# An embedding and interaction tower with two samples in each pair matmul, twelve one-hot tables in place of nine, and 26 unused matmuls

**Profile.** The page is one execution under the profiler, slowest core; times in us unless marked ns, Lnnn a source line. Parts: engine busy times, 40 slices in busy tenths (PEclk is TensorE's granted clock), DMA queues, the critical chain, the costliest instruction groups (busy, mean ns, idle before and its releaser), DMA issues.

```text
span 127.1 us, 3559 instructions
## 1 busy us (share of the span) xinstructions
PE 104.5 (82%) x1444; PEld 86.7 (68%) x1444; DVE 65.1 (51%) x148; ACT 75.5 (59%) x156; POOL 79.8 (63%) x72
## 2 busy tenths in 40 slices
PE   0004999999999998992599999998999894999992
PEld 0003776646556885471589999997999773998890
DVE  4106797596698592929403698920246320066211
ACT  4036697596698999929046666287167736355111
POOL 1878888888888888888777887878787720000000
PEclk9999999999999999999559999999999999599999
DMA  2996478576486999742121202112121210000000
GB/s 54 244 237 180 150 218 234 156 209 231 136 231 206 260 246 229 249 133 92 41 67 44 67 26 67 41 41 67 41 67 46 62 41 0 5 5 5 0 0 1
DMA packets 6218, 14.08 MB, mean 111 GB/s; under 512 B 1963, under 2 KB 2387, under 8 KB 6056
## 3 DMA queue, kind: packets, MB, share of 16 engines
q1 hardware_dynamic: 4028, 9.41, 26.5%
q0 software_dynamic: 2176, 4.46, 12.7%
HBM read 13.87 MB, written 0.00 MB: 109 GB/s over the span
## 4 chain that ended last, share of the span: by engine, by line
PE 43%; DMA 31%; DVE 10%; SPq 6%; issue 5%; ACT 4%; DVEq 0%; ACTq 0%
PE gram L335 23%; DMA ids_bc<-ids_onehot_dram 19%; PE gram L348 12%; DMA rows<-w_second_dram 11%; PE layer L361 4%; DVE onehot L537 3%; PE turned L316 3%; DVE z L555 2%; DVE table_lo L540 2%; ACT z L461 2%; SPq L239 2%; SPq L240 2%; PE layer L370 1%; ACT feats_b L454 1%; DVE feats_a L546 1%
## 5 line engine op out<-in xcount | busy, mean ns | idle before, releaser
L278 POOL DMA_INDIRECT rows<-tbl_dram,ids_sb x68 | 79.6, 1171 | 22.8 <-issue 20.4
L301 PE MATMUL gram<-onehot,table_hi 125*128 125x512 f32 x72 | 24.2, 461 | 12.2 <-DVE onehot L537 11.3
L537 DVE TENSOR_SCALAR onehot<-ids_bc,const_sb 125x512 fp32r<-125x512 int32 x54 | 23.0, 493 | 17.5 <-DMA ids_bc<-ids_onehot_dram 17.5
L555 DVE COPY_PREDICATED z<-mask_sb,gram 27x128 f32<-27x128 int32 (+1 forms) x64 | 17.8, 278 | 21.2 <-ACT z L461 19.9
L301 PEld LDWEIGHTS gram<-onehot,table_hi 125*128 125x128 f32 x72 | 13.8, 200 | 20.2 <-DVE onehot L537 17.1
L461 ACT ACTIVATE z<-gram 27x128 f32<-27x128 f32 (+1 forms) x64 | 16.3, 255 | 18.3 <-PE gram L335 17.7
L305 PE MATMUL gram<-onehot,table_lo 125*128 125x512 f32 x72 | 19.0, 407 | 0.8 <-DVE table_lo L540 0.8
L435 ACT ACTIVATE distance<-ids_bc,const_sb 125x512 f32<-125x512 int32 x18 | 12.1, 722 | 9.4 <-DMA ids_bc<-ids_onehot_dram 7.4
L305 PEld LDWEIGHTS gram<-onehot,table_lo 125*128 125x128 f32 x72 | 13.3, 192 | 6.4 <-DVE table_lo L540 3.7
L335 PE MATMUL gram<-feats_a 128*27 128x27 f32 x512 | 14.1, 193 | 3.1 <-DVE feats_b L546 3.1
L335 PEld LDWEIGHTS gram<-feats_a 128*27 128x27 f32 x512 | 13.7, 110 | 3.9 <-DVE feats_b L546 3.3
(11 more groups left out here) (21 smaller groups left out, 53.1 us busy)
## 6 DMA issues: line engine op xcount, KB each, us to landing
table_raw<-small_tables_dram SPq DMA_DIRECT2D x9, 448.0 KB
ids_bc<-ids_onehot_dram SPq DMA_DIRECT2D x9, 250.0 KB
rows<-tbl_dram,ids_sb POOLq DMA_INDIRECT x68, 5.1
w<-w_first_dram SPq DMA_DIRECT2D x1, 1024.0 KB
w_sb<-w_dram SPq DMA_DIRECT2D x1, 512.0 KB, 13.1
table_raw<-small_tables_dram SPq DMA_DIRECT2D x9, 52.0 KB
fixed_t<-dense_t_dram SPq DMA_DIRECT2D x1, 256.0 KB, 14.5
rows<-w_second_dram SPq DMA_DIRECT2D x1, 128.0 KB
```

What stands on the lines that cost most here:

```text
L278: pool.indirect_dma_start(rows[:, t, n, :], None, tables[f], bass.IndirectOffsetOnAxis(ap=ids_sb[:, t, n:n + 1], axis=0),).then_inc(rows_l ...
L301: pe.matmul(gram[:, b, :], table_hi[:, b, c, :], onehot[:, b, c, :], start=(c == 0), stop=False)
L537: dve.tensor_scalar(onehot[:, b, c, :], ids_bc[:, b, :], row_id[:, c:c + 1], None, ALU.is_equal).then_inc(dve_onehot[b], 1)
L555: last = dve.copy_predicated(z_view(t, q, j), mask, column_view(t, q, j, 0))
```

**Timings so far.**

- median of 3 runs: 130.96 us (129.99 to 131.86)
- profiled execution, span: 127.1 us
- TensorE matmul busy: 104.5 us (82%)
- VectorE, ScalarE, GpSimd busy: 65.1, 75.5, 79.8 us
- chain that ended last: PE 43%, DMA 31%, DVE 10%, SP queue 6%, issue 5%, ACT 4%

**Computes.**

```python
e = jnp.stack([tbl_0[ids[:, 0]], ..., tbl_25[ids[:, 25]]], axis=1)   # 512 samples, 26 tables, 128 values
combined = concatenate([dense[:, None, :], e], axis=1)               # 27 vectors a sample
interactions = einsum('bfd,bgd->bfg', combined, combined)
z = concatenate([dense, interactions[:, iu, ju]], axis=1)            # the 351 pairs above the diagonal
h = jnp.concatenate([z, r_dense_output], axis=1)
h = jnp.maximum(h @ W_top1 + b_top1, 0.0)                            # 607 -> 512
h = jnp.maximum(h @ W_top2 + b_top2, 0.0)                            # 512 -> 256
y = h @ W_top3                                                       # 256 -> 1
```

**Patch.** Three tables of 1,250 rows join the one-hot lookups, with 10 chunks each; 14 tables are left to GpSimd. The chunks are of 128 rows (the tables are padded with zeros outside the timed program). The ids are 16-bit and stay in SBUF for all twelve tables, loaded in four groups. The one-hot matrices go through a ring of 16 chunks, the loops are unrolled, the low part is split in pieces of two chunks, and each chunk's high and low matmul stand together. VectorE copies the turned rows of tiles 0 and 1, and adds the two halves of the first layer's weights in four pieces.

`feats` has 32 places a sample in place of 27, and one pair matmul takes two samples (64 columns loaded, 54 moved), alternating between the two halves of the partitions; of its output the two diagonal blocks are used. The pairs of one tile now take all four banks of `gram`, so `pairs(t)` waits for the merge of tile t-1. `turned` is one bank in place of two. The second and third layer of a tile are no longer taken apart. `keep_busy` adds 12, 4 and 10 matmuls of 128x128 whose results nothing reads, ahead of `pairs(1)`, `pairs(3)` and `first_layer(3)`.

```diff
+SMALL = [f for f in range(TABLES) if ROWS[f] == 1000]
+MEDIUM = [f for f in range(TABLES) if ROWS[f] == 1250]
+ONEHOT = SMALL + MEDIUM[:3]
+K = len(ONEHOT)
+CHUNKS = [8 if f in SMALL else 10 for f in ONEHOT]
+ACT_CHUNKS = [2 if f in SMALL else 3 for f in ONEHOT]
+RING = 16
+IDS_GROUPS = [(0, 1), (1, 4), (4, 8), (8, 12)]
...
-UNIT_SAMPLES = 2 * PER_BANK
+UNIT_SAMPLES = P // UNITS
+TWO = 2 * SLOTS
...
+        def two_samples(t, strip, i):
+
+            first = (2 * UNIT_SAMPLES * strip + 2 * i) * STRIP
+            return feats[t % 2][:, first:first + 2 * STRIP]
...
+            def load_table(i):
+
+                if i >= BUFFERS:
+                    sp.wait_ge(lo_done, FIRST_LO[i - BUFFERS + 1])
+                sp.dma_start(table_raw[:, i % BUFFERS, 0:CHUNKS[i], :], small_tables[i]
+                             ).then_inc(table_loaded[i % BUFFERS], 16)
+
+            def load_ids(g):
+                first, end = IDS_GROUPS[g]
+                ids = ids_onehot[first:end, :].unsqueeze(0).to_broadcast([P, end - first, BATCH])
+                sp.dma_start(ids_bc[:, first:end, :], ids).then_inc(ids_bc_loaded[g], 16)
...
+
+            load_table(1)
+            load_table(2)
+            load_ids(1)
+            load_table(3)
+            load_ids(2)
+            load_table(4)
+            load_ids(3)
+            load_table(5)
+            load_w1(0)
+            load_table(6)
+            load_w1(1)
+            load_table(7)
+            load_w1(2)
             sp.wait_ge(w1_more_cleared, 1)
             for strip, kts in DENSE_STRIPS:
                 sp.dma_start(w1_more[strip, kts, :], w1_second[strip, kts, :]).then_inc(w1_loaded, 16)
+            load_table(8)
+            load_w1(3)
...
+            def product(i):
+
...
+                    pe.matmul(gram[:, bank, :], table_hi[:, b, c, :], onehot[:, place, :],
                               start=(c == 0), stop=False)
-                pe.wait_ge(lo_done[b], v + 2)
-                for c in range(CHUNKS):
-                    last = pe.matmul(gram[:, b, :], table_lo[:, b, c, :], onehot[:, b, c, :],
-                                     start=False, stop=(c == CHUNKS - 1))
-                last.then_inc(product_done[b], 1)
+                    if c % LO_CHUNKS == 0:
+                        pe.wait_ge(lo_done, FIRST_LO[i] + c // LO_CHUNKS + 1)
+                    pe.matmul(gram[:, bank, :], table_lo[:, b, c, :], onehot[:, place, :],
+                              start=False, stop=(c == CHUNKS[i] - 1)).then_inc(chunk_used, 1)
...
+                    if n:
+                        pe.wait_ge(turned_read, n)
                     for k, f in enumerate(GROUPS[g]):
-                        last = pe.transpose(turned[n % 2][:, k, :], rows[:, t, GATHERED.index(f), :], identity)
+                        last = pe.transpose(turned[:, k, :], rows[:, t, GATHERED.index(f), :], identity)
...
+            def keep_busy(bank, times):
+                for _ in range(times):
+                    pe.matmul(bank, identity, const_sb[:, 0:P], start=True, stop=True)
+
+            def pairs(t):
+                pe.wait_ge(feats_fixed, (t + 1) * len(FIXED_PIECES))
+                pe.wait_ge(feats_gaps, 2)
                 pe.wait_ge(turned_read, (t + 1) * len(GROUPS))
+                if t == 0:
+                    pe.wait_ge(product_copied, K)
                 else:
+                for i in range(UNIT_SAMPLES):
+                    k, column = divmod(i, PER_BANK)
+                    for strip in range(STRIPS):
+                        last = pe.matmul(
+                            gram[2 * STRIP * strip:2 * STRIP * (strip + 1), k, column * TWO:(column + 1) * TWO],
+                            two_samples(t, strip, i),
+                            two_samples(t, strip, i).rearrange("p (b f) -> p b f", b=2)[:, :, 0:SLOTS],
+                            start=True, stop=True)
+                        if i == UNIT_SAMPLES - 1:
+                            last.then_inc(gram_strip, 1)
+
...
-            with pe.Fori(0, ROUNDS - 1) as v:
-                for b in range(BUFFERS):
-                    product(v, b)
             pe.wait_ge(consts_loaded, 16)
+            for i in range(0, 5):
+                product(i)
             transposes(0, [0, 1])
-            product(ROUNDS - 1, 0)
+            product(5)
             transposes(0, [2, 3])
-            product(ROUNDS - 1, 1)
-            transposes(0, [4])
-            product(ROUNDS - 1, 2)
-            transposes(1, [0, 1, 2])
-            pairs(0, [0])
-            transposes(1, [3, 4])
-            pairs(0, [1, 2, 3])
+            product(6)
+            product(7)
+            transposes(1, [0])
+            product(8)
+            product(9)
+            transposes(1, [1])
+            product(10)
+            transposes(1, [2])
+            product(11)
+            pairs(0)
+            transposes(1, [3])
+            keep_busy(layer1_out(0), 12)
             pairs(1)
             first_layer(0)
             transposes(2, [0, 1])
             second_layer(0)
-            transposes(2, [2, 3])
+            transposes(2, [2])
             third_layer(0)
-            transposes(2, [4])
+            transposes(2, [3])
+            pairs(2)
             first_layer(1)
-            pairs(2, [0, 1], interleaved=True)
-            second_layer(1, [0, 1])
-            pairs(2, [2, 3])
-            second_layer(1, [2, 3])
             transposes(3, [0, 1])
+            second_layer(1)
+            transposes(3, [2])
+            third_layer(1)
             first_layer(2)
-            third_layer(1)
-            transposes(3, [2, 3, 4])
+            transposes(3, [3])
+            pe.wait_ge(turned_read, TILES * len(GROUPS))
+            keep_busy(turned[:, 0, :], 4)
             pairs(3)
             second_layer(2)
-            first_layer(3, [0, 1])
             third_layer(2)
-            first_layer(3, [2, 3])
+            keep_busy(turned[:, 0, :], 10)
+            first_layer(3)
             second_layer(3)
             third_layer(3)
...
+            split_first(0)
+            split_first(1)
+            make_onehot(0)
+            split(1)
+            for i in range(1, K):
+                if i + 1 < K:
+                    split(i + 1)
+                make_onehot(i)
+                copy_product(i - 1)
+            copy_product(K - 1)
             act.wait_ge(params_loaded, 16)
-            copy_columns(0, [0])
-            copy_turned(1, [3, 4])
-            copy_columns(0, [1, 2, 3])
+            act.wait_ge(w1_summed, W1_PIECES)
+            copy_columns(0)
             copy_columns(1)
+            copy_turned(2, [0, 1])
...
-            copy_turned(2, [0, 1])
+            copy_turned(2, [2])
             relu_2(0)
-            copy_turned(2, [2, 3])
+            copy_turned(2, [3])
             copy_y(0)
-            copy_turned(2, [4])
+            copy_columns(2)
+            copy_turned(3, [0, 1])
             relu_1(1)
-            copy_columns(2)
             relu_2(1)
-            copy_turned(3, [0, 1])
+            copy_turned(3, [2])
+            copy_y(1)
             relu_1(2)
-            copy_y(1)
-            copy_turned(3, [2, 3, 4])
+            copy_turned(3, [3])
             copy_columns(3)
             relu_2(2)
-            relu_1(3, [0])
             copy_y(2)
-            relu_1(3, [2])
+            relu_1(3)
             relu_2(3)
...
+            for b in range(2):
+                gaps = feats[b][:, :].rearrange("p (s f) -> p s f", f=STRIP)[:, :, SLOTS:STRIP]
+                dve.memset(gaps, 0.0).then_inc(feats_gaps, 1)
...
+            def split_and_onehot(i):
+
+                if i in GROUP_OF:
+                    dve.wait_ge(ids_bc_loaded[GROUP_OF[i]], 16)
+                pieces = CHUNKS[i] // LO_CHUNKS
+                for c in range(DVE_CHUNKS[i]):
+                    compare(i, c)
+                    if c == 0 and i:
+                        dve.wait_ge(hi_done, i + 2)
+                    if c == 0 and i >= BUFFERS:
+                        dve.wait_ge(chunk_used, FIRST_CHUNK[i - BUFFERS + 1])
+                    if not i and c * LO_CHUNKS % (CHUNKS[0] // 2) == 0 and c < pieces:
+                        dve.wait_ge(hi_done, c * LO_CHUNKS // (CHUNKS[0] // 2) + 1)
+                    if c < pieces:
+                        subtract(i, c)
...
+            for i in range(0, 6):
+                split_and_onehot(i)
+            copy_turned(0, [0, 1])
+            split_and_onehot(6)
+            copy_turned(0, [2, 3])
+            split_and_onehot(7)
+            split_and_onehot(8)
+            copy_turned(1, [0])
+            dve.wait_ge(w1_loaded, 16 * (W1_PIECES + len(DENSE_STRIPS)))
+            split_and_onehot(9)
+            sum_w1(0)
+            sum_w1(1)
+            split_and_onehot(10)
+            copy_turned(1, [1])
+            sum_w1(2)
+            split_and_onehot(11)
+            copy_turned(1, [2])
+            sum_w1(3)
...
```

(134 more changed lines are left out.)

234 lines of the change are left out of this document (93 added, 141 removed).

**Predicted.** VectorE's work was taken to set the lookups, and copies and merges behind each tile to hold up the next pairs: 64 + 70 = 134 us of span, 7 more than before, so about 137 us against 130.96, between 128 and 142.

**Outcome.** Slower: a run takes 21.8% more time than it did.

The changed kernel takes 159.13 us (median of 4 runs, 158.95 to 160.31) where the kernel before took 131.41 beside it: a ratio of 1.2185, with a 95% interval of 1.2094 to 1.2276. Executions of one kernel can lie a few per cent apart, so the ratios use the faster group of each kernel alone, while the medians in microseconds are over all. The forecast was 137 us, with a range up to 142. The direction was right and the size was not.

What follows compares the result with a forecast made beforehand.

Steps and rivals of the forecast that it cites:

- the lookups: First stage, up to the first pair matmul: VectorE 54 us from a start near 6, pairs begin at about 64.
- the pairs and layers: Second stage, from the first pair matmul to the end: 70 us, where it took 65 before.
- as before: Second stage: tile 2's pairs start 28 us after tile 0's, the same as in the kernel before.
- from tile 2 to tile 3: Second stage, between the pairs of these two tiles: 20 us in place of 16.5.
- from there to the end: Second stage, from tile 3 to the end: 22 us in place of 20.
- The way to the other side: 16-bit compares faster, lookups end at 58 us; clock held up, second stage 62; time 124 us; faster 0.15.
- TensorE's saving: Pair matmuls: a two-sample tile takes 3.6 us where it took about 7; some 13 us of TensorE work go.
- the end of a tile: Behind a tile's pairs: four copies of 1.06 and one merge of 1.19, 5.4 us; 2.3 stood open before.
- A half clock after the longer waits could add some: TensorE in the second stage: a half clock after longer waits could add time; no size given.
- the ten unused matmuls: With the third layer of tile 2, ahead of the last first layer: tile 3 to end 22 us, not 20.

**Why the prediction was wrong in size.**

It gave the lookups 64 us and the pairs and layers 70; the trace shows 67.7 and 89.3. Of the 19.3 missed behind the lookups, 10.1 lie between the first pairs of tile 0 and those of tile 2 (38.1 in place of 28, "as before"), 4.6 from tile 2 to tile 3 (24.6 in place of 20) and 4.6 from there to the end (26.6 in place of 22). The forecast's sum itself is sound but for a rounding: 6.9 us more than 130.96 are 137.9 and not 137.

**The lookup stage: nearly right.** It was to be set by VectorE, with 31 us of compares, 16 of splits and 7 of other work, from a start at 6. In the trace the compares advance by 0.40 us and the splits by 0.33, so 30 and 17. The way to the other side, that compares of 16-bit ids run faster, did not come: they advance as with 32 bits. The turned copies and weight sums took 9.7 in place of 7, and the first compare began at 7.4. The pairs began 5.7 us later than before. That VectorE sets this time is read from its busy time (60.5 of 67.7 us); a run with nine tables in place of twelve took 12.7 us from VectorE and started the pairs only 2.7 us sooner, with turned rows and a lower clock in the way, so it isn't shown by experiment.

**TensorE's saving: right, and worth nothing.** A tile of two-sample pairs was put at 3.6 us and took 3.94 at the full clock, where the one-sample form, put back in the changed kernel, took 6.97. With the writes to z put in runs, the changed kernel took 150.8 us; with the one-sample matmuls, two sets of banks and writes in runs put back it took 152.2. So the 3 us a tile came to about nothing. That they went into the wait for copies that can only start behind the whole tile, in one set of banks, is read from the traces: no run has two-sample pairs with two sets.

**The merges: the term that was mis-sized.** The forecast priced the end of a tile at four copies of 1.06 and one merge of 1.19, 5.4 us. By the rows of before, the last merge alone stood open, because the others ran level with the copies. But two samples a matmul put neighbouring samples in different blocks of the output, so they are written to every second place of z. A merge of 27x128 went from 294 to 436 ns by that alone, the sixteen merges of a tile took 6.7 us in place of 4.7 while ScalarE's sixteen copies took 4.4, and the tail of a tile was 7.8 us in place of 5.4 in tiles 1 to 3: 1.1 and 6.7 of merges. In tile 0 it was 9.4, since VectorE had 2.2 us of copies for tile 1 ahead of the merges, which the forecast left out. Since the next pairs, or a ReLU behind the merges on VectorE, wait for it, the chain that ended last goes through the merges in all four tiles. With the writes in runs the kernel was 8.4 us faster (150.8). I carried over the duration of an instruction whose access pattern the change altered. The Trainium skill, "SBUF — State Buffer", section "Door 1: The DMA port swizzle", speaks of lines of 16 bytes in SBUF, and of full bandwidth with at least two accesses to a line. A step of two float32 values makes two accesses a line, so by that rule, as my estimate, the merge would have stayed at 0.29 us; ScalarE's copies agree with it (269 and 279 ns), VectorE's merges do not, and the measurement decides.

**The clock: named, and not priced.** "A half clock after the longer waits could add some" was left out of the 70 us. The pairs of tile 1 took 6.08 us after a wait of 6.4, 14 of the 16 matmuls of the next second layer 3.36 where all 16 take 2.05 at the full clock, and the ten unused matmuls 4.2, where the forecast had 2 for them and the third layer together. With unused matmuls filling all but 1.0 and 0.6 us of two waits, and none left behind the third layer of tile 2, those pairs took 3.94 us and the kernel 153.1, 6.1 us less; part of that is the ten matmuls leaving the path. The Trainium skill, "TensorE: Matmul & The Clock Gate", section "What's actually happening", says that the throttled state is the default and activity releases it; the trace agrees, at 6.08 us for the pairs without and 3.94 us with matmuls up to 1.0 us ahead of them.

**The unused matmuls where the change put them.** The ten stand behind the third layer of tile 2, which itself waits 6.3 us for VectorE, so they come after the wait and on the path. Taking all 26 out made the kernel 1.8 us faster. With them gone the last first layer took 6.05 us in place of 3.74, so they cost 4.2 us and gave back 2.3. The forecast had them on the path, which was right.

**The order of the layers: no cause of this size.** With the order of before put back the kernel took 158.6 us, and 149.8 against 150.8 with z in runs. The tile-0 ReLU still stood behind the merges of tile 1, and the first layer of tile 2 still came behind waits.

The main cause that the runs show is the step in the writes to z, which the forecast's 5.4 us for the end of a tile left out: 8.4 of the 28 us. The waits that nothing filled, with the lower clock behind them and the ten matmuls on the path, come next with 6.1, and both together give 12.8 (146.3 us). The serial tail of copies and merges is not by itself what made the kernel slower: with one-sample pairs, two sets of banks and writes in runs put back, the kernel still took 152.2 us, 21 more than before, so the tail, apart from the step in the writes, cancelled TensorE's saving and little more. Of the 15 us that remain with both causes taken out, 6 fall ahead of the first pairs. The other 9 aren't taken apart by a run. In the trace of the run with both taken out, two second layers and the pairs of tile 2 still take 12.4 us where they take 8.0 at the full clock, and TensorE waits about 1.3 us for the one bank of turned rows in tile 2 and again in tile 3, and 1.4 us behind each for a ReLU that stands behind a copy. That these make up the 9 is argued, not shown: no run gave the turned rows their second bank back.

**What to carry to other kernels.**

When a change halves the work of the busy engine, ask who reads its output and in what order the output now lies: here the saving of 3 us a tile came to nothing, and the step in the writes cost 8 us more. A duration may be carried from one kernel to the next only if the access pattern is the same too. The unused matmuls helped here where they reached nearly to the end of the wait that they were to fill (3.94 us for the pairs behind them). Behind a wait they cost 4.2 us and gave back 2.3, and ahead of an idle gap of 6.4 us they did nothing.

**What the hardware showed that was not expected.**

- A VectorE merge with predicate, 27x128 float32 from PSUM, took 294 ns writing in runs and 436 ns writing every second float32; ScalarE's copy of the same shape and step took 269 and 279 ns.
- ScalarE's copy of 128x512 turned values into `feats` took 1,214 to 1,249 ns with elements 27 floats apart (the kernel before) and about 1,030 with 32 apart (the changed kernel). No run took this apart from the other differences of the two.
- The compare with 16-bit ids advanced by 0.39 to 0.40 us, and so did the one with 32-bit ids (in the kernel before, six in a row span 2.46 us, the last about 0.48 of it): the narrower input gained nothing with a 32-bit output.
